# Three-hop adjacency kernel: other slots for the last twelve tiles of A, later loads of Y, and one addition moved behind three right sides

**Profile.** One profiled execution on the slowest core, in us unless ns is written; L12 is line 12 of the kernel. 1 busy time (PEld: TensorE's weight loads), 2 busy tenths in 40 slices (PEclk: granted clock), 3 DMA queues, 4 the chain that ended last, 5 costly groups with the idle time before them and its releaser, 6 DMA issues.

```text
span 971.2 us, 13436 instructions
## 1 busy us (share of the span) xinstructions
PE 959.3 (99%) x4272; PEld 792.1 (82%) x4272; DVE 785.3 (81%) x1312; ACT 631.3 (65%) x1071; POOL 604.1 (62%) x409
## 2 busy tenths in 40 slices
PE   8999999999999999899999999999999999999998
PEld 7888887888888888688888888888888888888887
DVE  7889788887879878688887877889989877787785
ACT  6899968777777775565555556565656555555652
POOL 3344599999989976647227643665998546423350
PEclk9999999999999999899999999999999999999999
DMA  6999975863849817752223424438744322324334
GB/s 201 327 265 255 274 271 198 297 229 125 309 184 316 323 46 280 323 197 99 97 95 114 166 103 140 141 112 325 246 152 142 127 90 98 141 91 148 134 126 174
DMA packets 58023, 181.70 MB, mean 187 GB/s; under 512 B 5984, under 2 KB 6240, under 8 KB 55392
## 3 DMA queue, kind: packets, MB, share of 16 engines
q1 hardware_dynamic: 48736, 155.67, 47.4%
q10 hardware_dynamic: 9216, 25.17, 6.6%
HBM read 136.77 MB, written 44.04 MB: 186 GB/s over the span
## 4 chain that ended last, share of the span: by engine, by line
PE 90%; POOL 4%; DMA 2%; issue 2%; ACT 1%; DVE 1%; SPq 0%; POOLq 0%; ACTq 0%; DVEq 0%
PE ps_proj L874 27%; PE ps_proj L875 27%; PE ps_proj L876 27%; PE ps_proj L798 3%; PE ps_proj L796 3%; PE ps_proj L797 2%; POOL a_raw L716 2%; DMA a_raw<-panels 1%; PE ps_turn L779 1%; POOL r_sum L742 1%; PE ps_proj L818 1%; DMA u_blocks<-panels 1%; DMA u_blocks<-weight 0%; ACT a_hi L952 0%; DVE u_blocks L1149 0%
## 5 line engine op out<-in xcount | busy, mean ns | idle before, releaser
L874 PE MATMUL ps_proj<-r_ring,a_hi 128*128 128x512 f32 x1248 | 486.8, 390 | 5.9 <-DVE a_lo L1112 4.2
L875 PE MATMUL ps_proj<-r_ring,a_hi 128*128 128x512 f32 x1248 | 486.4, 390 | 0.0
L876 PE MATMUL ps_proj<-r_ring,a_lo 128*128 128x512 f32 x1248 | 486.4, 390 | 0.0
L1149 DVE TENSOR_TENSOR u_blocks<-u_blocks,ps_proj 128x512 f32<-128x512 f32 x456 | 300.2, 684 | 117.5 <-PE ps_proj L876 117.1
L952 ACT ACTIVATE a_hi<-a_raw 128x1024 fp32r<-128x1024 f32 x139 | 147.7, 1063 | 266.5 <-PE ps_proj L876 263.8
L742 POOL TENSOR_TENSOR r_sum<-u_blocks 128x512 f32<-128x512 f32 x168 | 230.4, 1390 | 121.8 <-ACT r_ring L989 120.2
L874 PEld LDWEIGHTS ps_proj<-r_ring,a_hi 128*128 128x128 f32 x1248 | 234.9, 188 | 56.0 <-DVE a_lo L1112 5.1
L875 PEld LDWEIGHTS ps_proj<-r_ring,a_hi 128*128 128x128 f32 x1248 | 234.8, 188 | 48.8
L876 PEld LDWEIGHTS ps_proj<-r_ring,a_lo 128*128 128x128 f32 x1248 | 234.8, 188 | 48.7
L1127 DVE TENSOR_TENSOR r_ring<-ps_turn,r_ring 128x512 fp32r<-128x512 f32 x308 | 197.3, 682 | 0.0
L1112 DVE TENSOR_TENSOR a_lo<-a_raw,a_hi 128x1024 fp32r<-128x1024 f32 x105 | 144.3, 1374 | 23.6 <-ACT a_hi L952 23.6
(11 more groups left out here) (59 smaller groups left out, 603.7 us busy)
## 6 DMA issues: line engine op xcount, KB each, us to landing
a_raw<-panels SPq DMA_DIRECT2D x99, 512.0 KB, 4.2
a_raw<-a_sums SPq DMA_DIRECT2D x64, 512.0 KB, 3.2
y_spill<-a_raw SPq DMA_DIRECT2D x32, 512.0 KB, 4.5
u_blocks<-y_spill SPq DMA_DIRECT2D x16, 1024.0 KB, 7.8
u_blocks<-panels SPq DMA_DIRECT2D x29, 512.0 KB, 5.3
a_sums<-a_raw ACTq DMA_DIRECT2D x24, 512.0 KB, 3.7
a_raw<-x_units SPq DMA_DIRECT2D x32, 256.0 KB, 3.6
out<-u_blocks ACTq DMA_DIRECT2D x32, 256.0 KB, 2.3
```

The lines of the kernel that those rows point to most:

```text
L874: nc.tensor.matmul(bank, hi, u_lo, start=j == 0 and not more, stop=False, skip_group_check=more)
L875: nc.tensor.matmul(bank, hi, u_hi, start=False, stop=False, skip_group_check=more)
L876: last = nc.tensor.matmul(bank, lo, u_hi, start=False, stop=j == QB - 1, skip_group_check=more)
L1149: last = nc.vector.tensor_tensor(to, to, ps_hop[e % QB], ALU.add if into[b] > 0 else ALU.subtract)
```

**Timings so far.**

| What | Before |
|---|---|
| Time, median of 3 runs | 971.92 us (970.04 to 975.35) |
| The profiled execution: time, span | 973.01 us, 971.2 us |
| TensorE busy | 959.3 us (99%) |
| VectorE, ScalarE, GpSimd busy | 785.3, 631.3, 604.1 us |
| Granted TensorE clock, 390 to 410 us | 0.83 (1.00 in the stretches beside it) |
| GpSimd busy, 110 to 130 us and 160 to 250 us | 18.64 of 20 us, 86.76 of 90 us |
| DMA share, 340 to 370 us | 0.28 |

**Reference program.**

```python
# x (8, 2048, 128), adj (2048, 2048), weight_1 (128, 128, 7)
h = jnp.maximum(_layernorm(x, axis=-1), 0.0)
def step(carry, _):
    nxt = jnp.einsum('ij,bjc->bic', adj, carry)
    return (nxt, nxt)
_, xs = lax.scan(step, h, None, length=3)      # adj^1 h, adj^2 h, adj^3 h
parts = [h[..., None], xs, xs]                 # 7 terms
x = x + jnp.einsum('bnik,iok->bno', jnp.concatenate(parts, axis=3), weight_1)
```

**Patch.** The addition for step 2, (2, 0), is made by GpSimd behind the right sides 5, 6 and 7 and no longer ahead of them. Of the last twelve tiles of the first hop (steps 46 to 51) seven go to other slots: 9 to 12, where blocks 42 and 32 of U lay, now hold the tile of step 49 and three of the four tiles of step 50, and the four tiles of step 51 go to slots 4, 1, 0 and 3. The loads of Y of the second hop stand ahead of the tiles of steps 52 to 59 and no longer of 50, 51 and 53 to 58.

```diff
 GPSIMD_ADDS = {
-    5: [(2, 0)], 8: [(3, 0)], 14: [(6, 0), (6, 1), (6, 2)], 20: [(7, 0), (7, 1), (7, 2), (12, 0)], 22: [(13, 0)],
+    8: [(2, 0), (3, 0)], 14: [(6, 0), (6, 1), (6, 2)], 20: [(7, 0), (7, 1), (7, 2), (12, 0)], 22: [(13, 0)],
@@ A_SLOT
-    1, 11, 12, 1, 0, 3, 4, 2, 1, 0, 3, 0, 1, 3, 4,
+    1, 11, 12, 1, 0, 3, 9, 2, 10, 11, 12, 4, 1, 0, 3,
@@
-Y_LOADS = {17: (0, 21), 45: (0, 11), 50: (1, 31), 51: (1, 41), 53: (1, 42), 54: (1, 32), 55: (1, 12), 56: (1, 22), 57: (1, 21), 58: (1, 11)}
+Y_LOADS = {17: (0, 21), 45: (0, 11), 52: (1, 31), 53: (1, 41), 54: (1, 42), 55: (1, 32), 56: (1, 12), 57: (1, 22), 58: (1, 21), 59: (1, 11)}
```

**Outcome.** The kernel now needs 0.8% less time.

The changed kernel takes 964.69 us (median of 6 runs, 964.02 to 965.14); the kernel before took 971.95 us beside it. The ratio is 0.992, 95% interval 0.9902 to 0.9938, so 7.3 us are gained.

A forecast was written before the change was run, and what follows sets the result against it. After 85 us TensorE was taken to bound the kernel, but for waits at two places; 971.9 - 6.0 (end of first hop) - 1.5 (148 to 158 us) = 964.4 us, given as 964.6 us, 80% range 962.5 to 968.0.

The forecast's parts named there:

- the larger term: Last step of the first hop: TensorE's wait for late tiles and slow matmuls after it go, 6.0 us gained.
- the smaller one: 148 to 158 us: ready right sides fill GpSimd's idle time before the second product's addition, 1.5 us gained.
- both stalls: TensorE's later waits: 4.2 us for a split tile ending the first hop, 1.7 us for a right side at 148-158 us.
- the limit on the second gain: Of GpSimd's 3.4 us lead about 1.5 us remains, since the last two right sides need ScalarE copies made at 123.2 and 124.2 us.
- The stall at step 51, 6.0 us forecast: Last step of the first hop: 3.6 us of wait plus twelve matmuls at 0.43 in place of 0.23 us, all gained.
- the 12 x 0.20 us: After the wait at the first hop's last step, twelve matmuls take 0.43 us in place of 0.23 us each.
- The slots, given as one of the two means: End of first hop: slots free by about 369 us, with Y behind the tiles, let GpSimd finish additions near 381 us.
- The additions at the start, 1.5 us forecast: 148 to 158 us: three ready right sides fill GpSimd's 5.23 us idle; 1.5 of 2.3 us of waits counted.
- ScalarE's copies of the last right sides: Copies for the last two of six right sides, made only at 123.2 and 124.2 us, leave GpSimd about 1.5 us ahead.
- The way to end slower: Second hop: later Y blocks miss its first additions; two stalls with slow matmuls, 6 us each, about 976 us; slower 0.03.

**Why the prediction was right.**

The sum was right: 964.4 us by its terms, given as 964.6 us, and 964.69 us measured. That it came so close is in part luck: the larger term was 0.4 us too large and the smaller one at least 0.1 us too small. The place of both stalls was right; of the reasons given for them two were wrong, the slots and the limit on the second gain.

**The main cause.** Before, SyncE's queue held the loads of two blocks of Y, for the next hop, ahead of the tiles of A of steps 50 and 51. Each block waited at the head of the queue until VectorE had split the last right side that read its place, which goes by TensorE's steps. These are the queue's waits for that (total us, times, longest us; 330 to 400 us) and the issue of the second block in SyncE's timeline, both of the kernel before:

```profile
SPq L640 <- DVE r_ring L1127: 25.0, 2, 22.6
...
374.07 0.33 SPq L644 DMA_DIRECT2D u_blocks<-y_spill  x1
```

The first block waited until 363 us and the second until 374 us, and the tiles stood behind them. GpSimd then added late, and in the profiled execution TensorE waited 3.6 us at step 51, the last step of the first hop, and ran its next twelve matmuls at half rate. With the Y loads moved alone the kernel took 966.57 us beside 972.17 us, that is 5.6 of the 7.3 us, and the wait at step 51 was gone. With only the first block moved it took 971.87 us and with only the second 970.41 us, beside 972.38 us: each of the two makes the step late by itself.

**The stall at step 51, 6.0 us forecast: right in kind, 5.6 us measured.** The forecast was 3.6 us of wait and twelve matmuls that take 0.20 us longer each. The wait was much the same in the four profiles that have this stall whole (3.1 to 3.6 us: the kernel before, the addition alone, the slots alone, the first Y block alone), but the slow matmuls were not: twelve in the profile before, about nine with the addition moved alone, about eight with the first Y block alone, none with the slots moved alone. The mis-sized term is the 12 x 0.20 us: it took one execution's count for the typical one. That execution, at 973.01 us, was 1.1 us above the median; its mean granted clock was 0.996, while 25 of the 33 executions of the kernel before that were timed beside the experiments show 0.998, as does the profile with about nine.

**The slots, given as one of the two means: wrong.** The prediction named one block of Y in the queue, until 363 us, and put the lateness of step 51's tiles, until 376 us, down to slots that step 50's additions had to free. It overlooked the second block, which held the queue until 374.07 us; the slots cost 1.5 us more, and only because step 50's additions were late. With the new slots alone the kernel took 971.99 us beside 972.17 us, and with slots and Y loads 966.55 us, the same as with the Y loads alone. With the Y loads alone, in the old slots, the last tile is issued by 378.4 us and the additions end at 386.0 us; with the new slots as well they end at 381.9 us. In the trace before, the split tile reached TensorE 3.35 us after the additions' end (390.68 to 394.03 us); by that, an estimate, the old slots leave about 1 us to spare and the new ones over 5 us. They widen the margin and give no time.

**The additions at the start, 1.5 us forecast: 1.6 to 2.8 us measured.** With this part alone the kernel gained 2.75 us (ratio 0.9968, interval 0.9957 to 0.9980); the other two parts being there, it gains 1.6 us when each kernel is taken from its own time before and 1.9 us between the two times themselves (966.55 and 964.69 us). In the traces TensorE reaches the middle of step 8 2.1 us (alone) and 2.45 us (whole change) earlier, counted from step 0. GpSimd left the six right sides 127.28 - 125.58 = 1.70 us earlier, 1.45 us counted from step 0, which is the 1.5 us forecast. The reason forecast for it did not come about, though: ScalarE's copies of the last right sides were to hold GpSimd back, but it worked through the six without a wait and was 1.7 us ahead already when it began them (118.06 after 119.77 us). What took the rest of its lead was a tile: in the kernel after, GpSimd idles 1.74 us ahead of its second addition, (3, 0), until that tile lands at 115.55 us; before, it did not wait there. So the size of this part was right by luck.

The other 1.0 us came later, 0.86 us of it at the last addition of step 7, which took 3.27 us before and 2.41 us after. Before, it ran into an addition of VectorE. That one's row in VectorE's timeline of the kernel before:

```profile
142.01 1.22 DVE L1102 TENSOR_TENSOR u_blocks<-u_blocks,a_raw 128x1024 f32<-128x1024 f32 x1
```

and in GpSimd's timeline of the kernel before the addition behind the six right sides and the last one of step 7:

```profile
127.28 2.48 POOL L716 TENSOR_TENSOR a_raw<-a_raw 128x1024 f32<-128x1024 f32 x1
...
142.21 3.27 POOL L716 TENSOR_TENSOR a_raw<-a_raw,u_blocks 128x1024 f32<-128x1024 f32 x1
```

In the kernel after GpSimd comes first, and VectorE's addition is the one that takes longer. VectorE's timeline of the kernel after:

```profile
141.77 2.17 DVE L1102 TENSOR_TENSOR u_blocks<-u_blocks,a_raw 128x1024 f32<-128x1024 f32 x1
```

and GpSimd's:

```profile
140.45 2.41 POOL L716 TENSOR_TENSOR a_raw<-a_raw,u_blocks 128x1024 f32<-128x1024 f32 x1
```

GpSimd's 3.27 us stands in each of the traces that have this addition where it was (also with the Y loads alone, and with slots and Y loads). VectorE had slack here, 3.74 us of idle time before its next split in the kernel before and still 0.40 us after, and GpSimd had not; so by these rows coming first is worth 0.86 us to the chain, though no run changes this order alone. The Trainium skill, page "SBUF — State Buffer", section "SBUF: two separate sides", says of the port pair that the two engines share that it is "an exclusive lock, not a bandwidth split": of a GpSimd operation that reads SBUF and a VectorE operation with two inputs in SBUF, the one that starts first has it for the whole instruction. Both traces agree within 0.16 us: by that, GpSimd would take 1.02 us more when it starts 0.20 us behind VectorE, and took 0.86 us more; VectorE would take 1.09 us more when it starts 1.32 us behind GpSimd, and took 0.95 us more.

**The way to end slower** that the prediction named, later Y blocks that miss the second hop's first additions, did not come about: the second block of Y was issued at 376.64 us; with the median of 8.3 us from issue to landing for these blocks it lands near 385 us, an estimate, and TensorE waited for nothing after step 8.

**What to carry to other kernels.**

In a queue that works strictly in order, a transfer that must still wait for its place holds everything behind it; look for loads that could go out but stand behind one that can't, and move that one behind them if its own reader has time. Look for all of them: here two loads stood in the way, and moving the first alone gained nothing (971.87 us beside 972.38 us). Where a change has several parts that aim at one wait, try each alone: here the order of the queue did it all, and the new buffers gave no time with the old order nor with the new. A count of slow matmuls from one execution is one sample; take the size of a stall from several. Work of an in-order engine that is ready belongs ahead of work that waits for a transfer.

**What the runs showed of the hardware.**

- An addition of GpSimd and one of VectorE, both from SBUF to SBUF on 128x1024 floats, hardly overlapped (by under 0.2 us): 2.41 and 1.22 us alone, 3.27 us for GpSimd's when it began 0.20 us after VectorE's, 2.17 us for VectorE's when it began 1.32 us after GpSimd's. In the run with the addition moved alone, where it began 0.88 us after, VectorE's took 2.60 us.
- What a wait of 3.1 to 3.6 us of TensorE cost in clock differed from one profile to the next: afterwards the matmuls started 0.43 us apart, the 1.2 GHz level, for twelve matmuls in one, about nine in another, about eight in a third, and for none at all in the fourth; after the waits of 1.6 to 1.7 us (in step 8 before, and at step 51 with the second Y block moved alone) none was slow.
- The timed runs of the kernel before spread over 5.3 us and those of the kernel after over 1.1 us. The varying price of the stall fits that: of the 33 executions of the kernel before beside the experiments 31 show a mean granted clock of 0.995 to 0.998, and all 15 timed executions without the stall (the kernel after, the Y loads alone, slots and Y loads) 0.999 or 1.000. It is not the only place for slow matmuls, though: in the profile with the new slots alone the clock was 0.83 from 5 to 15 us, the first step began 2.0 us later, and none was slow at step 51. How often either happens in the timed runs is not shown.
- A tile of 512 KB landed in 7.22 us when a block of Y of 1 MB had been issued 1.5 us ahead of it, and in 5.06 us without that block.
